# Turning denominators and chunk maxima on VectorE in 32x32 blocks, and copying the mean there

**Profile.** The page is one execution under the profiler, slowest core; times in us unless marked ns, Lnnn a source line. Parts: engine busy times, 40 slices in busy tenths (PEclk is TensorE's granted clock), DMA queues, the critical chain, the costliest instruction groups (busy, mean ns, idle before and its releaser), DMA issues.

```text
span 189.4 us, 3125 instructions
## 1 busy us (share of the span) xinstructions
PE 180.3 (95%) x1170; PEld 93.2 (49%) x1170; DVE 120.6 (64%) x156; ACT 116.7 (62%) x194; POOL 142.2 (75%) x85
## 2 busy tenths in 40 slices
PE   7976989899999999999999999999999999999992
PEld 7844445445443655446444644456443644444442
DVE  3369476477476775768565856577576846519753
ACT  3585486785795497836786489647664546157511
POOL 4188759897899978997999979997999699960000
PEclk9996699999999999999999999999999999999999
DMA  5550000000000010001000010001000010001002
GB/s 125 197 205 0 0 3 0 2 0 5 0 0 0 3 59 2 0 4 54 3 3 2 2 55 3 0 2 55 3 0 0 6 55 0 0 2 59 0 22 91
DMA packets 3262, 4.84 MB, mean 26 GB/s; under 512 B 704, under 2 KB 1328, under 8 KB 3248
## 3 DMA queue, kind: packets, MB, share of 16 engines
q1 hardware_dynamic: 3248, 4.65, 7.0%
HBM read 2.49 MB, written 2.10 MB: 24 GB/s over the span
## 4 chain that ended last, share of the span: by engine, by line
PE 84%; DVE 5%; POOL 4%; ACT 2%; issue 1%; DMA 1%; SPq 0%; DVEq 0%; POOLq 0%; ACTq 0%
PE attn L795 27%; PE scores L740 26%; PE wide L713 10%; POOL prob_sum L290 4%; PE scores L700 3%; PE misc L818 3%; PE scores L824 3%; DVE chunk_max L547 3%; PE misc L803 2%; PE scores L706 2%; ACT probs L417 2%; PE misc L810 1%; PE misc L728 1%; DMA max_rows<-max_T 1%; PE attn L700 1%
## 5 line engine op out<-in xcount | busy, mean ns | idle before, releaser
L290 POOL TENSOR_TENSOR prob_sum<-prob_sum,probs 128x1024 f32<-128x1024 f32 x42 | 100.6, 2394 | 6.3 <-POOL prob_sum L290 0.5
L547 DVE TENSOR_REDUCE chunk_max<-wide 128x1 f32<-128x1024 f32 x60 | 73.4, 1223 | 43.5 <-PE wide L713 43.0
L417 ACT ACTIVATE probs<-scores 128x1024 f32<-128x1024 f32 x64 | 63.0, 1020 | 19.9 <-PE scores L740 18.8
L795 PE MATMUL attn<-probs,values 128*64 128x512 f32 x256 | 62.0, 605 | 0.0
L713 PE MATMUL wide<-k_hi,q_hi 64*128 64x512 f32 x120 | 29.9, 494 | 2.1 <-DVE chunk_max L547 2.1
L795 PEld LDWEIGHTS attn<-probs,values 128*64 128x64 f32 x256 | 15.5, 136 | 26.6 <-issue 22.1
L740 PE MATMUL scores<-q_hi,key_hi 64*128 64x512 f32 x128 | 27.7, 429 | 0.8 <-ACT probs L417 0.6
L740 PE MATMUL scores<-q_lo,key_hi 64*128 64x512 f32 x128 | 25.6, 394 | 0.0
L740 PE MATMUL scores<-q_hi,key_lo 64*128 64x512 f32 x128 | 25.5, 394 | 0.0
L290 POOL TENSOR_TENSOR prob_sum<-probs 128x1024 f32<-128x1024 f32 x7 | 16.7, 2384 | 10.5 <-ACT probs L417 10.5
L713 PEld LDWEIGHTS wide<-k_hi,q_hi 64*128 64x128 f32 x120 | 11.5, 187 | 24.8 <-DVE chunk_max L547 15.1
(11 more groups left out here) (123 smaller groups left out, 180.3 us busy)
## 6 DMA issues: line engine op xcount, KB each, us to landing
x_T<-in_x_turned_dram SPq DMA_DIRECT2D x8, 256.0 KB, 6.8
out_dram<-y_out SPq DMA_DIRECT2D x7, 256.0 KB, 2.0
out_dram<-y_out SPq DMA_DIRECT2D x2, 128.0 KB, 1.8
max_rows<-max_T SPq DMA_DIRECT2D x14, 4.0 KB
packed<-in_packed_dram SPq DMA_DIRECT2D x1, 192.0 KB, 4.0
packed<-in_packed_dram SPq DMA_DIRECT2D x1, 130.5 KB, 2.5
bp_all<-in_bp_dram SPq DMA_DIRECT2D x1, 32.0 KB, 4.6
beta_all<-in_beta_dram SPq DMA_DIRECT2D x1, 32.0 KB, 6.3
```

Of the source, the lines that this page charges most:

```text
L290: nc.gpsimd.tensor_tensor(prob_sum[b % 2][:, :], so_far[:, :], probs[i][:, :], ALU.add).then_inc(sum_done, 1)
L417: nc.scalar.activation(probs[i][:, :], scores[flip_of(b, i)][:, :], ACT.Exp, scale=SCALE).then_inc(exp_done, 1)
L547: nc.vector.reduce_max(chunk_max[:, p, j:j + 1], made_in[:, :], AX.X).then_inc(max_done, 1)
L795: product = nc.tensor.matmul(attn[x_half * C:(x_half + 1) * C, :], values[b][:, t * C:(t + 1) * C], probs[i][:, x_half * HALF:(x_half + 1) ...
```

**Starting point.**

| | us |
|---|---|
| median of three runs | 191.43 |
| the profiled execution, its time | 191.25 |
| its span, first to last instruction | 189.4 |
| TensorE matmul busy | 180.3 |
| VectorE busy | 120.6 |
| ScalarE busy | 116.7 |
| GpSimd busy | 142.2 |

**Reference program.**

```python
# x: (8, 32, 32, 64) float32; GROUPS = 8
xn = group_norm(x, gamma, beta)              # per image and group of 8 channels
xf = xn.reshape(B, 1024, 64)
q = xf @ wq + bq
k = xf @ wk + bk
v = xf @ wv + bv
attn = jnp.einsum('bnc,bmc->bnm', q, k) * scale
attn = jax.nn.softmax(attn, axis=-1)
out = jnp.einsum('bnm,bmc->bnc', attn, v)
out = out @ wp + bp
return (xf + out).reshape(B, H, W, C)
```

**Patch.**

- `chunk_max` gets 32 columns per image instead of 8, is cleared once at the start, and is written as fp32r. After the eighth reduction, four 32x32 transposes on VectorE (`turn_max`) turn it into `max_T`, whose first eight rows SyncE sends out as before. `transpose_max` and `copy_maxT` go.
- The denominators' matmuls take their queries in another order (eight runs of 32 per row block), so that one VectorE transpose of the 128x256 result in 32x32 blocks (`turn_denominators`) puts what is needed into eight columns of `den_T`; `invert` reads them from there. The two transposes on the matrix engine and ScalarE's `copy_den` go.
- The mean is copied by VectorE (`copy_means`), for z = 2 and 3 in one instruction. For b > 0 it waits for the denominators.
- On VectorE, the key steps (`key_steps`, now `later_steps`), the mean's copy, the transpose and the inversion stand between reductions 2 and 3; key steps and inversion stood between 4 and 5.
- On ScalarE, gain and normalisation stand ahead of the first exponential of a pass; they stood behind the third and the fourth.
- On GpSimd, `rstd_of(z)` stands ahead of the last sum of a pass; it stood behind it.

```diff
-        chunk_max = sb("chunk_max", [P, BATCH, T])
+        chunk_max = sb("chunk_max", [P, BATCH, SQUARE], fp32r)
...
-                if exists(z):
-                    rstd_of(z)
+                    if exists(z) and i == T - 2:
+                        rstd_of(z)
...
                 if b > 0:
                     copy_attn(b - 1)
+                    if exists(s):
+                        gain_of(s)
+                        normalise(s)
                 exp_tile(b, 0)
...
-                if exists(z):
-                    copy_mean(z)
-                if b > 0:
-                    copy_den(b - 1, misc)
-                    if exists(s):
-                        normalise(s)
                 exp_tile(b, 4)
...
+            def copy_means(b):
+                if b == 0:
+                    dve.wait_ge(mean_made, 4)
+                    first, count = 2, 2
+                else:
+                    dve.wait_ge(den_made, b)
+                    first, count = b + 3, 1
+                nc.vector.tensor_copy(minus_mean[:, first:first + count],
+                                      misc[:, 2 * P:2 * P + count]).then_inc(mean_done, 1)
...
+            def turn_max(p):
+                dve.wait_ge(max_done, T * p + T)
                 if p >= 3:
                     dve.wait_ge(max_placed[p % 2], 2 * DMA * ((p - 1) // 2))
...
+                for g in range(DEN_TILES):
+                    part = slice(g * SQUARE, (g + 1) * SQUARE)
+                    nc.vector.transpose(max_T[p % 2][:, part], chunk_max[part, p, :].bitcast(fp32)).then_inc(max_turned, 1)
+
+            def turn_denominators(b, made_in):
+                dve.wait_ge(den_made, b + 1)
+                nc.vector.transpose(den_T[b % 2][:, :], made_in[:, 0:PIXELS // DEN_TILES]).then_inc(den_turned, 1)
...
                 reduce_chunk(p, 2, wide)
+                if b > 0 and exists(s):
+                    later_steps(s)
+                if exists(z):
+                    copy_means(b)
+                if b > 0:
+                    turn_denominators(b - 1, misc)
+                    invert(b - 1)
                 reduce_chunk(p, 3, wide)
                 reduce_chunk(p, 4, wide)
...
-                if b > 0:
-                    invert(b - 1, misc)
-                    if exists(s):
-                        key_steps(s)
                 reduce_chunk(p, 5, wide)
...
-                copy_maxT(p)
+                turn_max(p)
...
             def denominators(b, term, to):
-                n = PIXELS // DEN_TILES
+                queries = term[:, :].rearrange("p (t g q) -> p g t q", t=T, g=DEN_TILES)
                 for g in range(DEN_TILES):
-                    product = nc.tensor.matmul(to[g * ROWS:(g + 1) * ROWS, 0:n], ones[:, 0:ROWS],
-                                               term[:, g * n:(g + 1) * n], start=True, stop=True)
+                    product = nc.tensor.matmul(to[g * ROWS:(g + 1) * ROWS, 0:PIXELS // DEN_TILES], ones[:, 0:ROWS],
+                                               queries[:, g], start=True, stop=True)
                 product.then_inc(den_made, 1)
-
-            def turn_denominators(b, to):
-                pe.wait_ge(den_copied, b + 1)
-                for k in range(2):
-                    turned = nc.tensor.transpose(to[:, k * P:(k + 1) * P], den_rows[b % 2][:, k * P:(k + 1) * P], identity)
-                turned.then_inc(den_turned, 1)
```

More of the change, by code:

```diff
@@ L21, in attention_block @@
     ROWS = P // DEN_TILES
+    SQUARE = 32
     SCALE = float(C) ** -0.5
@@ L91, in attention_block @@
         key_lo = [sb(f"key_lo{u}", [P, HALF], fp32r) for u in range(RING)]
-        max_T = [sb(f"max_T{u}", [T, P], fp32r) for u in range(2)]
+        max_T = [sb(f"max_T{u}", [SQUARE, P]) for u in range(2)]
         max_rows = [sb(f"max_rows{u}", [P, PIXELS], fp32r) for u in range(2)]
@@ L96, in attention_block @@
         attn_T = [sb(f"attn_T{u}", [P, HALF]) for u in range(2)]
-        den_rows = [sb(f"den_rows{u}", [P, PIXELS // DEN_TILES]) for u in range(2)]
+        den_T = [sb(f"den_T{u}", [P, PIXELS // DEN_TILES]) for u in range(2)]
         y_out = [sb(f"y_out{u}", [P, T * C]) for u in range(2)]
@@ L336, in sum_turned @@
                                      accum_out=sum_T[:, z:z + 1]).then_inc(sum_T_done, 1)
[L338 to L343, removed]
             def sum_squares(z):
@@ L348, in sum_squares @@
                 else:
-                    act.wait_ge(mean_done, z - 1)
+                    act.wait_ge(mean_done, max(z - 2, 1))
                 if z > 0:
@@ L370, in normalise @@
                 else:
-                    act.wait_ge(mean_done, s - 1)
+                    act.wait_ge(mean_done, max(s - 2, 1))
                     act.wait_ge(key_lo_done, s - 1)
@@ L671, in _ @@
             finish(b - 1)
-            invert(b, wide[:, HALF:PIXELS])
+            turn_denominators(b, wide)
+            invert(b)
             dve.wait_ge(inv_done, BATCH)
@@ L724, in next_max_chunk @@
                 max_chunk(p, j, wide)
-            def transpose_max(p):
-                pe.wait_ge(max_done, T * p + T)
-                nc.tensor.matmul(misc[0:T, 0:P], chunk_max[:, p, :], identity, start=True,
-                                 stop=True).then_inc(maxT_made, 1)
             def score_terms(b, i, terms, final):
@@ L918, in _ @@
                     pe.wait_ge(sum_T_done, 2)
-                    group_mean(2, misc[:, SECOND_MEAN_COL])
+                    group_mean(2, misc[:, MEAN_COL])
                 if exists(z):
                     pe.wait_ge(sum_T_done, z)
-                    group_mean(z, misc[:, MEAN_COL])
+                    group_mean(z, misc[:, SECOND_MEAN_COL if b == 0 else MEAN_COL])
                 if b > 0:
@@ L987, in _ @@
             next_max_chunk(p, 4)
-            turn_denominators(b - 1, misc)
             weigh_values(b, 2)
@@ L998, in _ @@
             start_tile(p, 1)
-            pe.wait_ge(inv_done, b)
-            transpose_max(p)
             weigh_values(b, 5)
@@ L1031, in _ @@
             weigh_values(b, 7)
-            turn_denominators(b, wide[:, HALF:PIXELS])
             for h in range(2):
```

80 lines of the change are left out of this document (31 added, 49 removed).

**Forecast.** The prediction took the matrix engine, 95% busy, as the bound. Its terms, 1.55 + 0.40 + 0.18 - 0.19 + 0.10 + 0 + 0.37 = 2.41 us, came off the median 191.43, giving 189.0 us, range 187.8 to 191.4.

**Outcome.** The edit saved 1.3% of the run time.

The changed kernel takes 189.14 us (median of four runs, 188.76 to 189.94) against 191.57 us for the kernel before beside it (191.23 to 191.85): a ratio of 0.9874 with an interval of 0.984 to 0.9909, 2.4 us less. The prediction was 189.0, with a range of 187.8 to 191.4. In the profiled execution the span went from 189.4 to 187.0 us.

A forecast was written before the change was run, and what follows sets the result against it.

The forecast's parts named there:

- The total: Whole kernel: all terms together gain 2.41 us, taken off the median 191.43 us, giving 189.0 us.
- The maxima's transpose: Matrix queue, b = 1 to 5: deleting the chunk-max transpose gains 0.31 us each, 1.55 us in all.
- The denominators' transposes: Matrix queue, b = 7: deleting them gains 0.37 us, with a full queue and no chunk loop beside it.
- The gate: Chunk 4 waits for reduction 3, 0.27 us late from VectorE's added work; net gain 0.10 each, b = 1 to 4.
- b = 6: Reduction 3 is 0.19 us late and the saved 0.37 is not gained, since chunk 5 waits for reduction 4: loses 0.19.
- b = 0: Residual behind the maxima on VectorE: the maxima's new path takes 0.85 us instead of 0.93, gain about 0.1.
- The eighth turn: Last denominators' transposes, on `wide`, beside ScalarE's copy of the last outcome: removing them is worth nothing.
- The moved steps: Key steps, normalisation and inverse deviation at new places cost nothing; ScalarE's first exponential keeps 0.26 us to spare.
- Cheap turns: Rival, chance 0.15: the 128x256 transpose takes 0.28 us and small ones overlap; gain 4.1 us, 187.3 us.
- The slower gate: Rival, chance 0.12: a slower 128x256 transpose makes VectorE's work before chunk 4 the bound; gain gone at 0.85 us, 192.0 at 0.95.
- ScalarE was not late: Rival, chance 0.12: gain and normalisation delay the first exponential, 0.3 us each in b = 1 to 5; 190.5 us.
- The strided queries: Rival, chance 0.06: denominators' matmuls slower by their strided operand, a doubling costing up to 8 x 0.57 us; 193.6 us.

The follow-up runs named there:

- e5: Kernel before with only the maxima's part: four 32x32 VectorE transposes replace the matrix engine's transpose and the copy; 190.64 us, ratio 0.9932.
- e8: Changed kernel with the maxima back on their old path (matrix-engine transpose, VectorE copy); 190.25 us, ratio 0.9944 to the kernel before.
- e1: Changed kernel with the mean's copy, denominators' transpose and reciprocal moved behind reduction 3; 189.19 us, ratio 0.9869 to the kernel before.
- e9: Changed kernel with mean's copy (except b = 0), transpose and reciprocal behind reduction 3, the last two behind reduction 6 in b = 6; 188.31 us, ratio 0.9816.
- e2: Changed kernel with a second, unused denominators' transpose ahead of the first in b = 1 to 6; 191.14 us, ratio 0.9967 to the kernel before.
- e6: Changed kernel with all four small transposes reading partitions 0 to 31, so the output is not the reference's; 188.37 us in one run.
- e3: Changed kernel with gain, normalisation and key steps at their places of before; 189.87 us, ratio 0.9902 to the kernel before.
- e11: The kernel of e3 once more, beside the changed kernel; 189.57 us, ratio 0.9886 to the kernel before.
- e10: Changed kernel with the key steps behind reduction 1 instead of reduction 2 in b = 1 to 5; 189.78 us in one run.

**Why the prediction was right, point by point.**

- **The total.** 2.41 us were forecast and 2.4 measured, and that it came so close is partly luck: b = 1 to 5 gained about 0.3 more than their terms (2.43 from the first tile of b = 1, 2.13 forecast), and b = 0, b = 6 and the end of the kernel about 0.3 less.
- **The maxima's transpose, 5 x 0.31.** Right; e5 shows 0.31 to 0.35 in each pass of b = 2 to 5.
- **The denominators' transposes, 0.37 in b = 7.** Right: 0.36.
- **The gate, 0.27 late and 0.10 net.** The mechanism and each duration held: reduction 3 starts 0.74 us after the denominators, as summed. The loss was 0.22, not 0.27, and the net about 0.15 (e8: 0.14 to 0.18 in b = 2 to 4). The term that was off is reduction 3 itself: started without a wait before it, it takes 1.18 in place of the 1.23 of the earlier trace rows; why was not tried. e1 and e9 put what VectorE adds at the gate at 0.22 per pass with a mean to copy, and e2 puts its slope at about 0.9.
- **b = 6, a loss of 0.19.** Right in sign, +0.23, but only 0.14 of it is the gate (e8). Chunk 5 waits for reduction 4 as before, 0.31 us now, so the saved 0.37 is not had. The other 0.09 (e5) was put at 0: behind reduction 7 the old copy ended after 0.85 us here (164.66 to 165.51), not the 0.93 of b = 3, and the four transposes end after 0.93 (162.48 to 163.41), since they take 0.89 where 0.80 was summed. The rows come that much later, and e6 shows that they end last there:

```profile
165.93 0.73 PE L736 MATMUL scores<-max_rows,guard 64*128 64x512 f32 x4 [0.60 <-DMA max_rows<-max_T]
```

- **b = 0, 0.10.** Missed, and small: 0. Behind reduction 7 the transposes do end sooner, after 0.92 us (41.59 to 42.51) where the copy took 1.01 (41.49 to 42.50). But `q_lo` (the low part of the queries), which stands on VectorE between the maxima and the residual, gives it back:

```profile
41.62 0.89 DVE L545 STREAM_TRANSPOSE max_T<-chunk_max 32x32 f32<-32x32 f32 x4
...
42.58 1.41 DVE L529 SCALAR_TENSOR_TENSOR q_lo<-scores,bias_q,q_hi 128x512 fp32r<-128x512 f32 x2
```

It starts 0.07 after the last transpose ends (as at the end of b = 3). Before, it started at 42.49, as the copy ended, and in e6, where all transposes read from partition 0, it starts at 42.27, 0.03 before the last one ends (42.31). So the start partition costs the instruction behind the four transposes as well, and the prediction counted it among the four alone.
- **The eighth turn, nothing.** Right: the matrix engine now waits 0.47 us for ScalarE's last copy in its place.
- **The moved steps at nothing.** Right in the sum (e3, e11), and the spare on ScalarE is close to what was worked out: the first exponential of b = 4 still waits 0.18 us for its scores (0.26 was forecast), and in b = 1, where it follows the normalisation without a wait, none is left.

```profile
105.13 0.30 ACT L350 ACTIVATE gain_col<-rstd,packed 128x1 f32<-128x1 f32 x1
...
106.87 1.96 ACT L410 ACTIVATE probs<-scores 128x1024 f32<-128x1024 f32 x2 [0.18 <-PE scores L736]
```

But one reason given for it was incomplete. I costed the key steps' new place by VectorE's idle time alone. They read SBUF twice while GpSimd adds, and they are short only because they start as a sum ends:

```profile
108.91 2.38 POOL L290 TENSOR_TENSOR prob_sum<-probs 128x1024 f32<-128x1024 f32 x1 [0.98 <-ACT probs L410]
...
111.27 0.55 DVE L523 TENSOR_TENSOR keyed<-keyed 128x384 f32<-128x384 f32 x1
...
111.44 7.67 POOL L290 TENSOR_TENSOR prob_sum<-prob_sum,probs 128x1024 f32<-128x1024 f32 x3
```

The sum ends at 111.29, the steps start at 111.27, and the next sum starts at 111.44. e10 shows 2.5 us in place of 0.55 when they start inside one.

- **The rivals.** Cheap turns would need 0.28 for the large transpose (it is 0.444) and overlap for the small ones (they start 0.23 apart). The slower gate would have needed 0.85. ScalarE was not late (above). The strided queries cost nothing.

**What to carry to other kernels.**

Taking work from the queue of an engine that is 95% busy pays only where that queue ends last: here 4.8 us were taken off and 2.4 us came back as idle time, about half of it waiting for the engine that took the work over and the rest at places where something else ended last. Before putting new work on an idle engine, look for the instruction behind it on that engine that the busy one waits for next, and put the work behind that instruction; the same edit, one instruction later in VectorE's queue, took the ratio from 0.9898 to 0.9816 here, 1.17 us by the passes. An idle slot for an instruction is not enough either: check whether it reads SBUF twice while GpSimd reads SBUF (e10).

**What the runs showed of the hardware.**

- A VectorE instruction with two SBUF inputs that starts while GpSimd adds two SBUF tensors is held until that instruction ends: 2.40 and 2.51 us in place of 0.55, while the transposes, which have one input, took 441 to 451 ns (128x256, from PSUM) and 198 to 203 ns (32x32, from SBUF) throughout the changed kernel. The Trainium skill says on the page "SBUF — State Buffer", section "Who interferes with whom", that a VectorE instruction with two SBUF inputs contends with a GpSimd instruction that reads SBUF, and that the shared ports are an exclusive lock; e1 and e10 agree with it, with these numbers.
- Short VectorE instructions overlap or not by their start partition: four 32x32 transposes take 0.48 us when all read from partition 0 and 0.89 us when they read from 0, 32, 64 and 96. The Trainium skill has this rule on the page "VectorE: DVE Perf Modes", section "Two Vector instructions with no wait between them", and e6 agrees.
- Not settled: in the profiled executions of e2, e10 and e11 one pass lost some 0.4 to 1.1 us, where the chain of waits has the row transfer of the maxima taking 2.72 to 3.08 us in place of the 1.75 it has elsewhere. Why it was late then was not tried. The change leaves less room for it: with 1.75 us the rows of b = 4 land about 0.9 us before they are needed in the kernel before, and about 0.6 in the changed one (estimates: the transfer counts from about 0.63 before the second issue's end, at 105.67 and 104.71, and the products that use the rows start at 107.71 and 106.43).
